# Second-layer tokens grouped by pair of experts in a fused two-layer graph and expert kernel

### What is the reference?

```python
x = x + _L0_gnn_ref(_layernorm(x), adj, ...)     # attention over the graph
x = x + _L0_ffn_ref(_layernorm(x), ...)          # shared + 2 of 8 experts, weighted
x = x + _L1_gnn_ref(_layernorm(x), adj, ...)     # gated graph convolution
x = x + _L1_ffn_ref(_layernorm(x), ...)

def _L1_ffn_ref(x, Wg, bg, W1, b1, W2, b2):
    gate_scores = x @ Wg + bg
    _, idx = jax.lax.top_k(gate_scores, 2)
    mask = jax.nn.one_hot(idx, 8).sum(axis=-2)
    ...
    h = gelu(einsum('td,edh->teh', xf, W1) + b1[None])
    y = einsum('teh,ehd->ted', h, W2) + b2[None]
    return einsum('ted,te->td', y, mf)
```

### What was edited?

In the second layer each token gets one slot, by its pair of experts (28 pairs), instead of two slots. Each tile of 128 slots is worked on by both experts of its pair, and their results are summed in PSUM. So a second-layer unit has 4 steps (2 experts x 2 parts of the hidden columns) instead of 2, and there is one scatter and one gather for a column of 128 tokens instead of two. The second layer's groups of blocks are 6, 6 and 4 instead of 4, 4, 4 and 4; rounded up to whole units they have 13, 13 and 11 units (37) where before there were 4 times 10 (40). The product down has the weights as its stationary operand, so that its result is turned; it is copied out, turned back by four transposes and copied again. The pairs are chosen and ranked in batches of up to 3 blocks, and tables of each tile's two experts are made by one more product. The first layer is as before.

```diff
+PAIRS = [(lo, hi) for lo in range(E) for hi in range(lo + 1, E)]
+NP = len(PAIRS)
 LAG = 3
...
+GROUPS = ((3, 4, 5, 4), (6,6,4))
+BATCH = 3
...
+    CHOICES = (2, 1)
+    JOBS = {r: COLS[r] * CHOICES[r[0]] for r in ALL}
+    UNITS = {(l, g): -(-((2 * COLS[l, g] * P // T + E - 1, COLS[l, g] * P // T2 + NP - 1)[l]) // (TPU, TPU2)[l])
+             for l, g in ALL}
...
-                    steps += (K0, K1)[l]
+                    steps += (K0, 2 * K1)[l]
...
+                n = STEP[d][0]
+                if d == LAST[n]:
+                    yield q, ("end", n)
+                    if n in UNIT2_NO:
+                        turning += [(q + 2, ("turn", n)), (q + 3, ("out", n))]
...
+                pool.indirect_dma_start(xs_d[r % XS], bass.IndirectOffsetOnAxis(ap=slots_of(layer, g, k, j), axis=0),
...
                 pool.indirect_dma_start(gy[:, n % 2, k, c, :], None, ys_d[layer, GROUP_OF[layer][b]],
-                                        bass.IndirectOffsetOnAxis(ap=slot_u[:, r, k, c0 + c:c0 + c + 1], axis=0))\
+                                        bass.IndirectOffsetOnAxis(ap=slots_of(layer, GROUP_OF[layer][b], k, c0 + c),
+                                                                  axis=0))\
                     .then_inc(gathered[n % 2], 16)
...
+                if name == "end" and b in UNIT2_NO:
+                    i = UNIT2_NO[b]
+                    act.wait_ge(down, LAST[b] + 1)
+                    if i == 0:
+                        act.wait_ge(a_out, NB)
+                    need(act, y_turned, i - 1)
+                    act.activation(wh_a[:, i % 2], ps_y[b % 2][:], ACT.Copy, scale=1.0 / WSCALE).then_inc(y_turn, 1)
+                if name == "out":
+                    f = KIND_NO[b]
+                    act.wait_ge(y_turned, UNIT2_NO[b] + 1)
+                    need(act, ys_stored[f % 3], 16 * (f // 3))
+                    act.activation(ysb[:, f % 3], ps_y[b % 2][:], ACT.Copy).then_inc(y_out, 1)
...
+            def choose_pair(layer, g, i):
+
+                n = C * BATCHES[layer, g, i][1]
+                at = PAIR * BATCH_NO[layer, g, i]
+
...
+                dve.tensor_tensor(code_r[:, 0:n], m_r[:, 1, 0:n], m_r[:, 3, 0:n], ALU.add).then_inc(p_top, 1)
+                done(11)
+                dve.wait_ge(tabled, TABLES)
+                dve.tensor_tensor(batch_of_pair(g, i), bcast(code_r[:, 0:n], NP),
+                                  codes[:].unsqueeze(1).to_broadcast([P, n, NP]), ALU.is_equal).then_inc(p_top, 1)
+
...
+            def give_pair_slots(g, batches):
+
+                def done(i):
+                    dve.wait_ge(p_group, GROUP2[g] + i)
+
...
-                    dve.wait_ge(gathered[n % 2], 16 * 2 * C * (n // 2 + 1))
-                    dve.scalar_tensor_tensor(xb, xb, -1.0, gy[:, n % 2, 0], ALU.add, ALU.add).then_inc(e_add, 1)
-                    dve.wait_ge(e_add, STORED[b] + 1)
-                    dve.tensor_tensor(xb, xb, gy[:, n % 2, 1], ALU.add).then_inc(gy_read, 1)
+                    dve.wait_ge(gathered[n % 2], GOT[1, b])
+                    dve.scalar_tensor_tensor(xb, xb, -1.0, gy[:, n % 2, 0], ALU.add, ALU.add).then_inc(gy_read, 1)
...
+            def pair_ranks(layer, g, i):
+
+                n = C * BATCHES[layer, g, i][1]
+                pe.wait_ge(p_top, PAIR * (BATCH_NO[layer, g, i] + 1))
+                bank_free("ranks", (layer, g, i))
+                o = s2[:, 0:(n + 1) * NP].rearrange("p (c e) -> p c e", e=NP)
+                mine = batch_of_pair(g, i)
+                pe.matmul(o[:, 0:n], after[:], mine, start=True, stop=False, skip_group_check=True)
+                for j in range(n):
+                    ins = pe.matmul(o[:, j + 1:n + 1], ones[:], mine[:, j:j + 1].to_broadcast([P, n - j, NP]),
                                     start=False, stop=j == n - 1, skip_group_check=True)
                 ins.then_inc(small_set, 1)
 
...
+                if layer == 1:
+                    j, k = divmod(k, K1)
+                    if k == 0:
+                        _, experts[n, j] = nc.values_load_multi_w_load_instructions(
+                            texp2_i[0:1, g, m, j], engines=(mybir.EngineType.PE,), min_val=0, max_val=E - 1,
+                            skip_runtime_bounds_check_because="the experts of a pair are sums of steps that end at 7 at most")
+                    for i in range(TPU2):
+                        t = slice(i * T2, (i + 1) * T2)
+                        e = experts[n, j][i]
+                        wh = w1_h[1][:, bass.ds(e, 1), k, :].rearrange("p e f -> p (e f)")
+                        wl = w1_l[1][:, bass.ds(e, 1), k, :].rearrange("p e f -> p (e f)")
+                        pe.matmul(h[:, t], wh, xs[:, 0, t], start=True, stop=False)
+                        pe.matmul(h[:, t], wh, xs[:, 1, t], start=False, stop=False)
+                        ins = pe.matmul(h[:, t], wl, xs[:, 0, t], start=False, stop=True)
+                    ins.then_inc(up, 1)
+                    return
...
+            def down_product_2(q):
+
+                n, k = STEP[q]
+                _, _, g, m = units[n]
+                y = ps_y[n % 2]
+                pe.wait_ge(h_low, q + 1)
+                if k == 0:
+                    y_free(n)
+                    tiles = is_of2[0:BR, g, m * TPU2:(m + 1) * TPU2]
+                    pe.matmul(y[:].rearrange("p (i t) -> p i t", t=T2), brow[:, D:2 * D],
+                              tiles.unsqueeze(2).to_broadcast([BR, TPU2, T2]), start=True, stop=False, skip_group_check=True)
+                j, k = divmod(k, K1)
+                for i in range(TPU2):
+                    t = slice(i * T2, (i + 1) * T2)
+                    e = experts[n, j][i]
+                    wh = w2_h[1][:, bass.ds(e, 1), k, :].rearrange("p e d -> p (e d)")
+                    wl = w2_l[1][:, bass.ds(e, 1), k, :].rearrange("p e d -> p (e d)")
+                    pe.matmul(y[:, t], wh, hhi[q % 4][:, t], start=False, stop=False, skip_group_check=True)
+                    pe.matmul(y[:, t], wh, hlo[q % 4][:, t], start=False, stop=False, skip_group_check=True)
+                    ins = pe.matmul(y[:, t], wl, hhi[q % 4][:, t], start=False, stop=q == LAST[n], skip_group_check=True)
                 ins.then_inc(down, 1)
...
+                if name == "turn":
+                    pe.wait_ge(y_turn, UNIT2_NO[b] + 1)
+                    transposes(ps_y[b % 2], wh_a[:, UNIT2_NO[b] % 2]).then_inc(y_turned, 1)
```

More of the change, by code:

```diff
@@ L87, in mk_adj_ffn_kernel @@
     COLS = {r: C * SIZE[r] for r in ALL}
[L88 to L92, removed]
+    COLS_MAX = max(COLS[r] for r in ALL if r[0] == 0)
+    CHOICES = (2, 1)
+    JOBS = {r: COLS[r] * CHOICES[r[0]] for r in ALL}
+    UNITS = {(l, g): -(-((2 * COLS[l, g] * P // T + E - 1, COLS[l, g] * P // T2 + NP - 1)[l]) // (TPU, TPU2)[l])
+             for l, g in ALL}
+    TILES_MAX = max(UNITS[r] * TPU for r in ALL if r[0] == 0)
+    TILES2_MAX = max(UNITS[r] * TPU2 for r in ALL if r[0] == 1)
+    SLOTS_MAX = -(-max(UNITS.values()) * UNIT // (3 * P)) * 3 * P
+    assert SLOTS_MAX % (3 * P) == 0 and TILES2_MAX <= P
+    BATCHES = {(1, g, i): (first, min(BATCH, SIZE[1, g] - first)) for g in range(len(GROUPS[1]))
+               for i, first in enumerate(range(0, SIZE[1, g], BATCH))}
+    BATCH_NO = {r: n for n, r in enumerate(BATCHES)}
+    BATCHES_OF = [sum(r[1] == g for r in BATCHES) for g in range(len(GROUPS[1]))]
+    COLS_B = C * BATCH
+    assert (COLS_B + 1) * NP <= BLK
     EPP = C // K1
@@ L108, in plan @@
         ffn = {r: [("F", *r, n) for n in range(UNITS[r])] for r in ALL}
-        scatters = {r: [("scatter", *r, j, k) for j in range(COLS[r]) for k in range(2)] for r in ALL}
+        scatters = {r: [("scatter", *r, j, k) for j in range(COLS[r]) for k in range(CHOICES[r[0]])] for r in ALL}
         owners, used = [None] * PLACES, [0] * PLACES
@@ L164, in plan @@
                     routed_at[l, g] = t
-                    route_in[t].append((l, g))
                     ROUTES.append((l, g))
+                    if l == 0:
+                        route_in[t].append((l, g))
+            for (l, g, i), (first, n) in BATCHES.items():
+                if part0.get(("C", START[l, g] + first + n - 1), t) + 3 == t:
+                    route_in[t].append((l, g, i))
             def gathers(kind, layer, todo, limit):
@@ L170, in gathers @@
                     if (kind, b) not in given and done_at.get((layer, GROUP_OF[layer][b]), t) < t and len(held) < limit:
-                        if len(jobs_in[t]) + 2 * C <= JOBS_IN_BEAT:
+                        if len(jobs_in[t]) + CHOICES[layer] * C <= JOBS_IN_BEAT:
                             held.append((kind, b))
                             given[kind, b] = t
-                            jobs_in[t] += [("gather", layer, b, c, k) for c in range(C) for k in range(2)]
+                            jobs_in[t] += [("gather", layer, b, c, k) for c in range(C) for k in range(CHOICES[layer])]
```

(129 more changed lines are left out.)

171 lines of the change are left out of this document (128 added, 43 removed).

### Where does the old version spend its time?

How to read it: one execution, slowest core, us unless ns; L and a number is a source line. 1 busy time by engine, 2 the same in 40 slices (tenths; PEclk the granted TensorE clock), 3 DMA queues, 4 the chain that set the end, 5 groups by cost and what they waited for, 6 DMA issues and landing times.

```text
span 1059.0 us, 27360 instructions
## 1 busy us (share of the span) xinstructions
PE 775.0 (73%) x9002; PEld 628.3 (59%) x9002; DVE 672.1 (63%) x2131; ACT 565.0 (53%) x1021; POOL 632.1 (60%) x616
## 2 busy tenths in 40 slices
PE   6877669899998987898897887679608968208700
PEld 2435547788787775787776677567607756207500
DVE  3668988797778876876786656857565555204311
ACT  1226556677776765586666566558515755105400
POOL 2010471268711687488833878567877777777775
PEclk9968789999999999899899998889768988659955
DMA  3294246454531343465453545369428588329532
GB/s 102 81 257 133 78 114 143 86 129 111 110 81 43 74 96 86 94 109 109 110 107 66 116 111 111 81 106 187 111 69 165 129 171 176 102 70 166 154 83 69
DMA packets 256884, 119.04 MB, mean 112 GB/s; under 512 B 163396, under 2 KB 247401, under 8 KB 256758
## 3 DMA queue, kind: packets, MB, share of 16 engines
q1 hardware_dynamic: 240374, 83.71, 38.2%
q0 software_dynamic: 16384, 33.59, 11.5%
HBM read 32.30 MB, written 51.38 MB: 79 GB/s over the span
## 4 chain that ended last, share of the span: by engine, by line
POOL 40%; PE 22%; issue 16%; DVE 14%; DMA 5%; ACT 3%; SPq 1%; POOLq 0%; DVEq 0%; ACTq 0%
POOL xs L715 19%; POOL gy L730 17%; PE ps_y L1308 3%; PE ps_h L1269 3%; DVE hlo L1140 3%; PE ps_y L1310 2%; PE ps_y L1309 2%; DMA xs_t<-xs 2%; PE ps_h L1271 2%; PE ps_h L1270 2%; PE ps_h L1181 1%; POOL rs_b L705 1%; DMA xs<-xhl,slot_u 1%; PE ps_h L1180 1%; PE ps_s L1153 1%
## 5 line engine op out<-in xcount | busy, mean ns | idle before, releaser
L730 POOL DMA_INDIRECT gy<-ys,slot_u x256 | 267.2, 1044 | 128.1 <-issue 73.3
L1140 DVE TENSOR_TENSOR hlo<-h,hhi 128x512 f16<-128x512 f32 x304 | 207.9, 689 | 181.5 <-ACT hhi L826 180.5
L715 POOL DMA_INDIRECT xs<-xhl,slot_u x256 | 271.8, 1062 | 75.7 <-issue 75.2
L824 ACT ACTIVATE h<-ps_h 128x512 f32<-128x512 f32 x304 | 182.7, 601 | 243.5 <-PE ps_h L1271 157.7
L826 ACT ACTIVATE hhi<-ps_h 128x512 f16<-128x512 f32 x304 | 182.6, 601 | 0.0
L1308 PE MATMUL ps_y<-w2p_h,hhi 128*128 x640 | 133.2, 226 | 26.0 <-DVE hlo L1140 25.3
L1269 PE MATMUL ps_h<-xs_t,w1p_h 128*128 128x128 f16 x640 | 135.8, 231 | 12.6 <-DMA xs_t<-xs 5.3
L1269 PE MATMUL ps_h<-xs_t,w_h 128*128 128x128 f16 x320 | 74.0, 239 | 83.6 <-DMA xs_t<-xs 71.0
L1270 PE MATMUL ps_h<-xs_t,w1p_h 128*128 128x128 f16 x640 | 133.6, 227 | 0.0
L1309 PE MATMUL ps_y<-w2p_h,hlo 128*128 x640 | 133.4, 226 | 0.0
L1271 PE MATMUL ps_h<-xs_t,w1p_l 128*128 128x128 f16 x640 | 133.3, 227 | 0.0
(11 more groups left out here) (256 smaller groups left out, 2203.3 us busy)
## 6 DMA issues: line engine op xcount, KB each, us to landing
ys<-ysb SPq DMA_DIRECT2D x80, 256.0 KB
xs<-adj_b SPq DMA_DIRECT2D x9, 1024.0 KB, 6.0
X<-in_x SPq DMA_DIRECT2D x16, 256.0 KB, 3.3
xs<-xhl,slot_u POOLq DMA_INDIRECT x256, 2.2
gy<-ys,slot_u POOLq DMA_INDIRECT x256
result<-X SPq DMA_DIRECT2D x16, 256.0 KB
adj_a<-in_adj SPq DMA_DIRECT2D x16, 128.0 KB, 2.3
adj_b<-in_adj SPq DMA_DIRECT2D x32, 64.0 KB
```

Of the source, the lines that this page charges most:

```text
L715: pool.indirect_dma_start(xs_d[r % XS], bass.IndirectOffsetOnAxis(ap=slot_u[:, r, k, j:j + 1], axis=0), xhl_of(layer, START[layer, g] + j ...
L730: pool.indirect_dma_start(gy[:, n % 2, k, c, :], None, ys_d[layer, GROUP_OF[layer][b]], bass.IndirectOffsetOnAxis(ap=slot_u[:, r, k, c0 + ...
L824: act.activation(h32[b % 2][:], ps_h[b % 3][:], ACT.Gelu, scale=1.0 / WSCALE)
L1140: dve.tensor_tensor(hlo[b % 4][:], h32[b % 2][:], hhi[b % 4][:], ALU.subtract).then_inc(h_low, 1)
```

### How fast was the old version?

| | before |
|---|---|
| median of 3 runs | 1066.39 us |
| profiled execution | 1060.87 us, its span 1059.0 us |
| PE (TensorE) busy | 775.0 us (73%), 9002 matmuls |
| DVE (VectorE) busy | 672.1 us (63%) |
| ACT (ScalarE) busy | 565.0 us (53%) |
| POOL (GpSimd) busy | 632.1 us (60%), 616 instructions |
| chain that ended last, by engine | POOL 40%, PE 22%, issue 16%, DVE 14%, DMA 5% |

### Faster or slower?

Slower: a run takes 3.1% more time than it did.

The kernel after takes 1099.4 us (median of 4 runs, 1090.96 to 1102.72) against 1067.39 us before: a ratio of 1.0314, 95% interval 1.0277 to 1.0351. The profiled execution has a span of 1096.9 us. The change made the kernel 3.1% slower.

The account below looks back on a forecast made before the run. GpSimd bounds the kernel before from about 640 us, TensorE after the change: from 636 us, about 4,650 matmuls take 383 us, to 1019 us, plus about 36 us of last gathers gives 1055 us, range 1022 to 1100 us.

Parts of the forecast that it names:

- That the bound moves from GpSimd to TensorE: From about 640 us on: 128 fewer GpSimd instructions, some 163 us, against 68 more second-layer steps, so TensorE bounds the kernel.
- The count of added matmuls: Second layer on TensorE: 68 more steps of 24 matmuls, 1,632, plus 148 transposes less about 120 bias products.
- at that rate they take 383 us: After 636 us: about 4,650 matmuls at 12.15 per us take 383 us, so the last ends at 1019 us.
- The end after the last matmul: Gathers of the last group: 57 us with 42 GpSimd instructions before; 16 fewer at 1.27 us leave about 36 us.
- The strongest way to the other side: Over 90 steps after the last graph block, not overlapped, at 10.6 matmuls per us: end near 1110 us; slower had chance 0.35.
- The old stretch behind the 10.6: The last expert stretch of the kernel before: 488 matmuls in 46 us, 10.6 per us.

### Why was the prediction wrong?

**The main cause.** The change trades GpSimd's indirect DMAs for expert steps on TensorE, and the steps cost more. With one scatter and one gather for a token, and the old steps, the kernel took 991.0 us, 77 us less than before. The whole change took 1099.4 us. So 68 more second-layer steps (148 instead of 80), with what comes with them, took 108 us. That it is mainly the steps was shown from both sides: 24 steps of unused tiles left out took 42 us away, and 28 more steps (groups of 4 blocks, in batches of 4) added 73 us. Without the 74 steps of the second experts (and with results not turned) the kernel took 1005.3 us: those steps are worth 96 us, and the larger groups and the pair arithmetic make up the 14 us by which this is above 991.0 us.

**Where the steps come from.** A token meets two experts in either form, so the useful work is the same: 64 tiles of tokens, each worked on twice, or 128 tiles each worked on once. The difference is all room for padding. With 28 pairs the tables keep room for 27 more tiles in each of three groups, as each pair can leave a tile part-filled; rounded up to units that is 148 tiles, which go through two experts each, 296 passes. With 8 experts they kept room for 7 more in each of four groups: 160 tiles, one pass each.

**That the bound moves from GpSimd to TensorE: right.** TensorE's wait for scattered tokens, 66 us between 742 and 954 us, vanished, and GpSimd's busy share fell from 60% to 46%.

**The count of added matmuls: right.** 1,662 more were measured; the forecast was 1,632 plus 148 less about 120, so about 1,660.

**The step that failed: "at that rate they take 383 us".** The prediction took 12.15 matmuls per us, the best stretch of the kernel before, for all that was left after 636 us (about 4,650), and so put the last matmul at 1019 us. It came at 1067 us. Of the 48 us, 15 are 185 more matmuls left at 636 us than forecast (4,835 by the windows), and 33 are the rate: those 4,835 took 431 us, 11.2 per us, though the clock was at 0.95 to 1.00. The 185 are not added work. The kernel after had done 176 fewer by 636 us, 87 of them fewer by 212 us and 92 fewer between 530 and 636 us; the prediction let it be level with the kernel before there, and why it was not stays open. In the best stretch (212 to 318 us of the kernel before) only 798 of the 1,288 matmuls were of steps whose expert comes from a register; the rest was mainly graph blocks and the shared expert, whose weights have fixed places. There, too, a first-layer unit loads its expert numbers once in 4 steps, a second-layer unit once in 2. In a stretch of nothing but second-layer steps each tile of each step has address work in TensorE's queue. With the experts written in as constants such steps ran at 16.3 instead of 11.5 matmuls per us at the same full clock, the 4,823 matmuls after 636 us took 380 us, 12.7 per us, and the kernel took 51 us less. So without the address work the forecast rate would have been met. Where the 33 us lie is less clear: about 16 of them are before 848 us, among graph blocks, where constants raised the count only from 2,385 to 2,454; what else held the rate there was not told apart.

The gap from 16 to 11 per us is not the clock's: it was 1.00 in both stretches, and within a tile the matmuls start 0.05 to 0.07 us apart in both. Near 890 us of the kernel before, with the clock down, they start 0.11 us apart. The Trainium skill, page "TensorE: Matmul & The Clock Gate", section "What you observe", gives gaps of about 56 ns fast and 107 ns slow for bf16 matmuls of 128x128x128; these f16 matmuls of the same size agree.

**The end after the last matmul: nearly right, in part by luck.** 36 us were forecast, 30 us measured. The forecast took 16 of the 42 GpSimd instructions away; in fact only 16 gathers were left, 26 fewer, which at 1.27 us each would make 24 us. But the first of them started 3.8 us after the last matmul, behind the store of the last unit, where in the kernel before GpSimd was busy without a pause at that point. With these sizes the sum is 1055 + 15 + 33 - 6 = 1097 us, the span of the profiled execution.

**The strongest way to the other side came close to what happened.** The prediction named over 90 steps behind the last graph block at 10.6 matmuls per us, for 1110 us, and gave slower a chance of 0.35. From 848 to 1060 us the kernel ran 2,378 matmuls, most of them of expert steps, at 11.2 per us. The old stretch behind the 10.6 (at a clock of 0.92) was the closest in kind to what the change adds, and the sum should have leaned on it. Whether the place of the steps in the plan costs anything in itself stays open: with groups of 4 blocks the first second-layer product came at 696 us instead of 699 us, so the steps hardly moved, and the kernel took 1172.0 us with 28 steps more.

**What was not at fault.** Turning the results, with 148 transposes and 37 more copies, costs nothing measurable: without it the kernel took 1101.1 us, a ratio to the kernel before of 1.031 (1.0277 to 1.0344) against 1.0314 (1.0277 to 1.0351).

### What carries over to other kernels?

Sorting by a finer key saves traffic but pays in padding: count the static tiles times the passes over each (here 296 against 160), not the tokens, before trading one bottleneck for another. Price added work by the stretch of the old trace that is most like it in kind, not by the fastest one. And where matrices are chosen by a register, look at the distances between the single matmuls: a busy share of 92% hid nearly a third of TensorE's rate (11.5 against 16.3 matmuls per us).

### What did the runs show of the hardware?

Choosing weights by a register is dear when each tile has only three short matmuls. The trace of the kernel after shows two address operations in TensorE's queue for each tile of a product (46 and 32 ns up, 32 and 32 ns down) and a distance of 0.11 to 0.12 us instead of 0.05 to 0.06 us at most new tiles at a clock of 1.00. The load of four expert numbers, once in two steps, takes 0.33 us there, and the matmuls around it start 0.5 to 0.7 us apart. The profile puts part of this idle time down to a gelu that the step did not need; only the run with constants told it apart. By ScalarE's instructions in the two stretches of 22 us (two gelus for a step and two copies for a unit of 4 steps, so 2.5 for a step: 26 with the register, 37 with constants) a step took about 2.1 us against 1.5 us.

Matmuls of 128 columns, each with a weight load of its own, started 0.05 to 0.06 us apart with the experts as constants, and 359 matmuls were done in 22 us, 0.061 us each with the transposes and bias products among them. The Trainium skill, page "TensorE: Matmul & The Clock Gate", section "Back-to-back issue gap", gives about 81 ns per matmul as the sustained figure for a stream of weight loads and matmuls of 128 columns. The run differs from this, and the measurement decides.

An indirect DMA of 128 rows mostly took GpSimd 0.94 to 0.97 us and 0.30 us of issue, also where 16 of them stood alone at the end of the kernel: 128 of these removed were worth 77 us, 0.6 us each, about half of what they occupied.
